# Attend: accumulating gathers instead of a side buffer and an addition on DVE

**Trace summary.** How to read it: one execution, slowest core, us unless ns; L and a number is a source line. 1 busy time by engine, 2 the same in 40 slices (tenths; PEclk the granted TensorE clock), 3 DMA queues, 4 the chain that set the end, 5 groups by cost and what they waited for, 6 DMA issues and landing times. The chain is left out here.

```text
span 6087.6 us, 109319 instructions
## 1 busy us (share of the span) xinstructions
PE 4415.5 (73%) x20702; PEld 3143.9 (52%) x20703; DVE 3533.5 (58%) x11545; ACT 2390.3 (39%) x5908; POOL 3267.6 (54%) x3294
## 2 busy tenths in 40 slices
PE   1998577666677654555659999996555569888887
PEld 1888344444444433554547777765444535444444
DVE  4997256666655646666653333333555567777776
ACT  1999234444444423443323333331111134333333
POOL 3776523333456754433554232453545677777776
PEclk9999677776766656778889999997666689999998
DMA  4997323333334424444445444443545334444334
GB/s 87 324 329 285 107 69 109 105 104 108 112 115 124 124 80 129 136 128 123 131 122 140 124 127 126 131 128 81 129 113 120 95 87 127 118 117 114 110 107 102
DMA packets 905461, 782.72 MB, mean 129 GB/s; under 512 B 86768, under 2 KB 755469, under 8 KB 905070
## 3 DMA queue, kind: packets, MB, share of 16 engines
q1 hardware_dynamic: 795038, 568.31, 31.4%
q0 software_dynamic: 95200, 197.12, 12.3%
q10 hardware_dynamic: 14832, 13.51, 1.1%
HBM read 430.30 MB, written 359.82 MB: 130 GB/s over the span
## 5 line engine op out<-in xcount | busy, mean ns | idle before, releaser
L1526 POOL DMA_INDIRECT attend_side<-t_nodeq,const_qidx x392 | 400.4, 1021 | 697.5 <-DVE attend_z L1550 595.3
L875 PE MATMUL relate_pm<-relate_mk,const_Wrel 128*128 128x512 f32 x1616 | 762.3, 627 | 0.0
L1395 POOL DMA_INDIRECT norm_ring<-t_h,const_gidx x391 | 391.1, 1000 | 627.8 <-PE norm_sums L1448 459.3
L1395 POOL DMA_INDIRECT weigh_ring<-t_h,const_gidx x391 | 380.8, 974 | 481.8 <-PE weigh_sums L1448 271.3
L738 POOL DMA_INDIRECT relate_got<-t_state,relate_gi x416 | 496.0, 1192 | 152.4 <-issue 124.4
L781 DVE SCALAR_TENSOR_TENSOR relate_mk<-relate_marks,relate_ehT 128x512 f32<-128x512 uint8 x808 | 499.4, 685 | 121.7 <-ACT relate_ehT L838 108.3
L1395 POOL DMA_INDIRECT close_ring<-t_mix,const_gidx x391 | 387.7, 992 | 338.8 <-PE close_sums L1448 152.7
L1448 PE MATMUL close_sums<-close_ring,close_pick 128*128 x1568 | 329.6, 395 | 276.2 <-DVE close_pick L1426 209.0
L1636 PE MATMUL attend_sums<-attend_ring,attend_pick 128*128 x1568 | 515.2, 491 | 0.0
L875 PEld LDWEIGHTS relate_pm<-relate_mk,const_Wrel 128*128 128x128 f32 x1616 | 320.7, 204 | 371.2 <-issue 301.0
L750 POOL DMA_INDIRECT t_sums<-relate_row,relate_si x392 | 441.2, 1125 | 126.6 <-issue 118.8
(11 more groups left out here) (295 smaller groups left out, 10206.6 us busy)
## 6 DMA issues: line engine op xcount, KB each, us to landing
t_node<-enter_hp SPq DMA_DIRECT2D x97, 512.0 KB
t_state<-close_xo SPq DMA_DIRECT2D x97, 260.0 KB
relate_x<-t_state SPq DMA_DIRECT2D x97, 260.0 KB
t_sums<-const_zeros SPq DMA_DIRECT2D x97, 258.0 KB
relate_ag<-t_sums SPq DMA_DIRECT2D x97, 258.0 KB
enter_x<-in_x_dram SPq DMA_DIRECT2D x97, 256.0 KB
t_xb<-enter_xb SPq DMA_DIRECT2D x97, 256.0 KB, 3.3
t_nodeq<-enter_hq SPq DMA_DIRECT2D x97, 256.0 KB
```

What stands on the lines that cost most here:

```text
L875: te.matmul(self.pm[g.half % len(self.pm)][:, :], self.c["Wrel"][:, r, :], self.mk[:, r % self.MK], start=r == 0, stop=r == self.R - 1).th ...
L1395: pl.indirect_dma_start(out=self.ring[:, (t % RING) * D:(t % RING + 1) * D], out_offset=None, in_=self.table[:, :], in_offset=bass.Indirec ...
L1526: pl.indirect_dma_start(out=self.side[:, t % (Q * self.SIDE) * D:(t % (Q * self.SIDE) + 1) * D], out_offset=None, in_=self.side_table[:, : ...
```

**Starting point.**

| what | us |
|---|---|
| the profiled execution | 6089.38 |
| its span in the trace | 6087.6 |
| first gather of the attend phase starts at | 629.2 |
| last product of a slice starts at | 2264.4 |

**Task.**

```
h = relu(_ln(x @ W1 + b1, g1, bt1))
row, col = (edge_index[0], edge_index[1])        # source and destination of each edge; edges are sorted by col
h_src = h[row]
ef = concatenate([h_src, h[col]], axis=1)
edge_weights = sigmoid(relu(ef @ We1 + be1) @ We2 + be2)[:, 0]
aggr = segment_sum(edge_weights[:, None] * h_src, col, num_segments=n)
gate = sigmoid(concatenate([h, aggr], axis=-1) @ Wg + bg)
h_new = gate * aggr + (1.0 - gate) * h
```

**Patch.** The side buffer, its semaphore and DVE's addition go. The destination's row is gathered with an accumulating indirect DMA (`compute_op=ALU.add`) on to the second half of the source's row, in the ring. POOL issues these additions two quads behind the gathers (`BEHIND = 2`), after it has waited for the quad's rows to land, and reports a quad as ready when the additions of the quad after it have been issued and its own have landed. DVE's reduction reads the ring directly. The waits that paced POOL by the side buffer are gone; what is left is the wait for a free place in the ring.

```diff
-    SIDE = 4
+    BEHIND = 2
...
-            if k >= self.SIDE:
-                pl.wait_ge(self.side_free, k + 1 - self.SIDE)
-                pl.sem_inc(self.passed, 1)
-            for q in range(Q):
-                t = g * Q + q
-                pl.indirect_dma_start(
-                    out=self.side[:, t % (Q * self.SIDE) * D:(t % (Q * self.SIDE) + 1) * D], out_offset=None, in_=self.side_table[:, :],
-                    in_offset=bass.IndirectOffsetOnAxis(ap=self.c["qidx"][:, t:t + 1], axis=0)).then_inc(self.gathered[k % 4], 16)
-            if k >= 1:
-                pl.wait_ge(self.gathered[(k - 1) % 4], 32 * Q * ((k - 1) // 4 + 1))
-                pl.sem_inc(self.rows_done, 1)
-        pl.wait_ge(self.gathered[(EG - 1) % 4], 32 * Q * ((EG - 1) // 4 + 1))
+            if k >= self.BEHIND:
+                self.add_side(pl, k - self.BEHIND)
+        for k in range(EG - self.BEHIND, EG):
+            self.add_side(pl, k)
+        pl.wait_ge(self.added[(EG - 1) % 4], 16 * Q * ((EG - 1) // 4 + 1))
         pl.sem_inc(self.rows_done, 1)
 
+    def add_side(self, pl, k):
+
+        pl.wait_ge(self.gathered[k % 4], 16 * Q * (k // 4 + 1))
+        pl.sem_inc(self.passed, 1)
+        for q in range(Q):
+            t = (EG - 1 - k) * Q + q
+            pl.indirect_dma_start(
+                out=self.ring[:, (t % RING) * 2 * D + D:(t % RING + 1) * 2 * D], out_offset=None, in_=self.side_table[:, :],
+                in_offset=bass.IndirectOffsetOnAxis(ap=self.c["qidx"][:, t:t + 1], axis=0),
+                compute_op=ALU.add).then_inc(self.added[k % 4], 16)
+        if k >= 1:
+            pl.wait_ge(self.added[(k - 1) % 4], 16 * Q * ((k - 1) // 4 + 1))
+            pl.sem_inc(self.rows_done, 1)
...
         dve.wait_ge(self.rows_done, k + 1)
-        dve.tensor_tensor(self.z[:, :, :], self.rows(at, D), self.side[:, bass.ds(beside, Q * D)]
-                          .rearrange("p (q w) -> p q w", w=D), ALU.add).then_inc(self.side_free, 1)
-        dve.drain()
         if not isinstance(k, int):
             dve.wait_ge(self.att_done, k)
         for q in range(Q):
-            last = dve.scalar_tensor_tensor(self.z[:, q], self.z[:, q], 0.0, self.c["We2"][:, :], ALU.max, ALU.mult,
+            last = dve.scalar_tensor_tensor(self.z[:, q], self.ring[:, bass.ds(at + (q * 2 + 1) * D, D)], 0.0, self.c["We2"][:, :], ALU.max, ALU.mult,
                                             accum_out=self.score[:, q:q + 1])
```

More of the change, by code:

```diff
@@ L1496, in __init__ @@
         self.ring = ph.sb("ring", [P, RING * 2 * D])
-        self.side = ph.sb("side", [P, self.SIDE * Q * D])
         self.z = ph.sb("z", [P, Q, D])
@@ L1501, in __init__ @@
         self.degrees = ph.ps("degrees", (P, GROUP))
-        self.side_free = ph.sem("side_free")
+        self.added = ph.sems("added", 4)
         self.score_done = ph.sem("score_done")
@@ L1520, in gathers @@
                     in_offset=bass.IndirectOffsetOnAxis(ap=self.c["gidx"][:, t:t + 1], axis=0)).then_inc(self.gathered[k % 4], 16)
-            if k >= self.SIDE:
-                pl.wait_ge(self.side_free, k + 1 - self.SIDE)
-                pl.sem_inc(self.passed, 1)
-            for q in range(Q):
-                t = g * Q + q
-                pl.indirect_dma_start(
-                    out=self.side[:, t % (Q * self.SIDE) * D:(t % (Q * self.SIDE) + 1) * D], out_offset=None, in_=self.side_table[:, :],
-                    in_offset=bass.IndirectOffsetOnAxis(ap=self.c["qidx"][:, t:t + 1], axis=0)).then_inc(self.gathered[k % 4], 16)
-            if k >= 1:
-                pl.wait_ge(self.gathered[(k - 1) % 4], 32 * Q * ((k - 1) // 4 + 1))
-                pl.sem_inc(self.rows_done, 1)
-        pl.wait_ge(self.gathered[(EG - 1) % 4], 32 * Q * ((EG - 1) // 4 + 1))
-        pl.sem_inc(self.rows_done, 1)
+            if k >= self.BEHIND:
[3 more added lines that the diff above has]
+        pl.wait_ge(self.added[(EG - 1) % 4], 16 * Q * ((EG - 1) // 4 + 1))
+        pl.sem_inc(self.rows_done, 1)
+    def add_side(self, pl, k):
[10 more added lines that the diff above has]
+            pl.sem_inc(self.rows_done, 1)
     def places(self, k):
         g = k * -1 + (EG - 1)
-        return (g % self.QUADS) * (Q * 2 * D), (g % self.SIDE) * (Q * D)
-    def rows(self, at, lo):
-        return self.ring[:, bass.ds(at, Q * 2 * D)].rearrange("p (q w) -> p q w", w=2 * D)[:, :, lo:lo + D]
+        return (g % self.QUADS) * (Q * 2 * D)
     def score_quad(self, dve, k):
-        at, beside = self.places(k)
+        at = self.places(k)
         if not isinstance(k, int):
@@ L1560, in scale_quad @@
     def scale_quad(self, act, k):
-        at, _ = self.places(k)
+        at = self.places(k)
         if not isinstance(k, int):
```

**Estimate beforehand.** The prediction took PE's slices and block work to bound most of attend, and POOL's gathers its last 400 us. Terms of -65, -10 and +18 us gave -57 us, to about 6030 us, range 5990 to 6080.

**Effect.** New time over old: 0.9958, so close to no change.

The changed kernel took 6061.09 us (median of 8 runs, 6056.74 to 6070.62), the kernel before 6087.53 us (8 runs, 6077.25 to 6095.69): a ratio of 0.9958, 95% interval 0.9947 to 0.9969, or 26 us less. The gain is not in the attend phase. The table takes each phase from its first gather to the first gather of the next one, and the last to the span's end.

A forecast was written before the change was run, and what follows sets the result against it.

The forecast's parts named there:

- POOL sets the pace in the last 400 us of attend, and running further ahead will relieve it: Attend's last 400 us: gathers set the time; POOL's longer lead removes 65 of PE's 83.7 us of waits for late picks.
- the sum: Attend only: 65 us less at the dense end, 10 less in the middle, 18 more at the start, -57 us.
- The change leaves their number alone: Attend's dense end: still eight gathers for a quad, 0.94 us and a 0.30 us gap each, about 10 us.
- strongest way to the other side: Attend's accumulating gathers take POOL 0.5 us longer, a dense quad 12 us, kernel about 6105 us; chance of slower 0.10.
- The start gets 18 us later: Attend's start: first score waits for 24 gathers of 1.25 us, until near 659 us; PE's first product: +18 us.
- The dropped DVE addition gives 10 us in the middle: Middle of attend: DVE loses a 0.69 us addition per quad; PE's 60.3 us of pick waits shrink by about 10.

**Why the prediction was right in direction and wrong in size and cause.**

**The main cause of the measured 26 us lies outside the change's own phase.** The change made DVE's program 84 instructions longer, which moved all of DVE's later loops. With 84 empty instructions put into the kernel before, behind attend, that kernel took 6055.4 us for 6086.38 us, less than the changed kernel's 6061.09 us, and its attend phase was within 2 us of the old one. With 44 more in the changed kernel, so that the later loops lie one whole instruction packet (8,192 bytes) further down than in the kernel before, it took 6099.19 us: 0.18% slower than before (interval 0.08 to 0.28%). So the change itself costs time: 13 us with the old layout, 6 us with the new one (6061.09 for 6055.4 us); why the two differ was not tested.

Most of the layout's gain is in the close phase: 680.1 us before, 651.4 us after. Before, DVE stood still for about 4 us once a lap, with two instruction packets beginning in each of these nine gaps and 63 packets in the phase; after, no such gap in those laps and 17 packets. PE's waits for the picks that DVE makes there fell from 209.0 to 171.3 us. The relate phase, 14 us shorter, follows the layout as well (1201.1 us with the 84 empty instructions, 1209.9 us with the 44), but by a way that stays open, as DVE's gaps grew there. The forecast of a faster kernel thus held by luck: it had this reason nowhere.

The Trainium skill, in the page "Runtime: NRT & Kernel Launch", section "Instruction fetch mechanics", says that a taken branch to a place outside the pages at hand forces a fetch before the engine can go on. The trace agrees: DVE's gaps in close, 4.0 to 4.4 us, come once a lap and each has two instruction packets in it, and 46 packets are gone where the gaps are gone. The page puts the blocks at 16 KiB; here the packets are of 8,192 bytes, and moving the program by 8,192 bytes brought the old pattern back, so the measurement decides.

Step by step:

- **POOL sets the pace in the last 400 us of attend, and running further ahead will relieve it: right, but for less than forecast.** With the same schedule and the addition left out of the gathers, attend took 1681.6 us for 1711.0 us, and PE's waits for late picks after 1900 us fell from 83.7 to 33.7 us: 50 us, where 65 were forecast. The kernel then took 6024.91 us, 30 us under the kernel before at the same layout (6055.4 us). So even at the price that the sum assumed, the change would have given some 30 us and not 57.
- **"The change leaves their number alone", and so a quad still costs POOL 10 us: this is the step that failed.** The number held, the price did not. The sum took the accumulating gather at the plain one's 0.94 us. Its median was 1.55 us, a quad cost 12.5 us, and PE still waited 65.0 us for late picks: 19 us gained where 65 were forecast (12 us against the 77.1 us of the kernel before with 84 empty instructions, whose attend is the same program). The accumulating form costs attend 1718.4 - 1681.6 = 36.8 us, about 8 us of it before the first product. The prediction had this as its strongest way to the other side, at 0.5 us more per gather and 6105 us in all; 0.57 us on average and 6099.19 us were measured, once the layout was the old one. It was given a chance of 0.10.
- **The start gets 18 us later: right in number, by luck.** It came 16.8 us later, but for another reason. The first score was counted as waiting for 24 gathers and additions at the plain price; it began at 655.57 us, when 12 gathers and 4 additions had landed, and before the next four additions began at 658.29 us. At the plain price, with the addition left out, the first product came only 9.2 us later than before; the dearer additions made up the other 7.6 us.
- **The dropped DVE addition gives 10 us in the middle: wrong.** PE waited 60.3 us for picks between 1000 and 1900 us, 63.2 us in the changed kernel and 65.7 us with plain gathers. Dropping DVE's additions took nothing off these waits.
- **Nothing outside attend was in the sum.** Yet close and relate together became 42 us shorter, more than the 31.5 us by which the two profiled executions differ.

Attend's own balance is 16.8 us more at the start and about 9.5 us less behind it, 7.4 us more in all.

**What to carry to other kernels.**

Before a gain or loss of some tenths of a per cent is put down to a change, take the time phase by phase: if phases with the same instructions moved, the layout of the program is a suspect, and empty instructions behind the change, in either kernel, separate the two. Price a new form of an operation by a run of its own before the sum, above all when the engine that issues it is the one that sets the pace. A deeper lead moves work of a busy engine to earlier slack, but it first delays the beginning by whatever is queued ahead of the first result.

**What the runs showed of the hardware.**

- An indirect gather of 128 rows of 512 bytes that adds to what lies in SBUF held POOL for a median of 1548 ns, and a plain one 944 ns; it moved the same bytes in 112 more packets.
- A loop's laps can cost an engine 4 us each or nothing by where its program lies: DVE's nine gaps in close went with 84 instructions put in ahead of it and came back with 128, and with them 46 packets of 8,192 bytes; two packets begin in each gap.
- A longer stall isn't always a loss. In relate the 84 instructions, in either kernel, raised the instruction packets from 25 to 125 and DVE's longest gap that no other engine explains from 4.1 to 7.9 us (5.2 us with 128), and the phase was still 11 to 14 us shorter than in the kernel before. POOL, which hardly waits there, was busy 936.89 us in that phase before, 926.22 us after, 927.76 us in the kernel before with 84 empty instructions and 939.37 us in the changed kernel with 44. Its gathers and stores were shorter where DVE stalled. That this is what shortened the phase was not tested and stays open.
- The norm phase was about 3 us longer in all four other programs (1046.5 to 1046.8 us) than in the kernel before (1043.3 us); the cause stays open.
